# Graph attention in fp32: the cast of the one-hot rows a step earlier on ScalarE, and all eight heads weighed by VectorE

## What was changed

ScalarE's cast of the one-hot rows is moved from the middle of its step, 14 steps behind the step's first work, to the end of its step, 13 steps behind. ScalarE's weighing of the eighth head, its exponential for it, and the two semaphores that announced them go; VectorE's multiplication takes all eight heads. The lists of semaphores and their names are cut.

```diff
+LAG_ROWS = 13
 LAG_WEIGH = 14
 LAG_SUM = 15
 LAG_EVAC = 31
-SPLIT = 7
...
-        last_weight = sb("at_last_weight", [P, 2, TILES, HEADS - SPLIT])
...
-                gather_tiles(nc, pool, g.idx_kv, (weighed, weighed_too), fetch)
+                gather_tiles(nc, pool, g.idx_kv, (weighed,), fetch)
...
                         evacuate(n, 1, words, w)
 
-                    if now := at(LAG_WEIGH):
-                        n, slot, turn = now
-                        par, place = divmod(slot, DUOS)
-                        if place == 0:
-                            act.wait_ge(hot_in[par], 16 * turn + 16)
-                        need_summed(act, n - HRING + 1)
-                        act.copy(hot[:, slot % HRING].rearrange("p j e -> p (j e)"), hot8[:, par, place, :]).then_inc(h_cast, 1)
-
                     if now := at(LAG_EVAC // 2):
...
                         act.wait_ge(lowered, b + 1)
-                        act.activation(last_weight[:, par], scores[:, :, SPLIT:HEADS], ACT.Exp).then_inc(last_ready, 1)
                         need(act, merged, b - 1)
                         need(act, weighed, DUOS * b)
                         act.activation(fade[:, par, :], soft(FADE_AT, HEADS), ACT.Exp).then_inc(faded, 1)
                         act.activation(weight, scores, ACT.Exp).then_inc(weights_ready, 1)
 
-                    if now := at(LAG_WEIGH):
+                    if now := at(LAG_ROWS):
                         n, slot, turn = now
                         par, place = divmod(slot, DUOS)
                         if place == 0:
-                            act.wait_ge(last_ready, 2 * turn + par + 1)
-                        need_summed(act, n - WRING + 1)
-                        for j in range(2):
-                            d = act.activation(wv[:, slot % WRING, j, SPLIT * UHEAD:UROW], kv[:, 2 * slot + j, D + SPLIT * UHEAD:SLOT], ACT.Copy,
-                                               scale=last_weight[:, par, 2 * place + j])
-                        d.then_inc(weighed_too, 1)
+                            act.wait_ge(hot_in[par], 16 * turn + 16)
+                        need_summed(act, n - HRING + 1)
+                        act.copy(hot[:, slot % HRING].rearrange("p j e -> p (j e)"), hot8[:, par, place, :]).then_inc(h_cast, 1)
...
                         t.wait_ge(weighed, n + 1)
-                        t.wait_ge(weighed_too, n + 1)
                         t.wait_ge(h_cast, n + 1)
...
-                        v.tensor_tensor(wv[:, slot % WRING, :, 0:SPLIT * UHEAD].rearrange("p j (h e) -> p j h e", h=SPLIT),
-                                        weight[:, 2 * w:2 * w + 2, 0:SPLIT, None].to_broadcast([P, 2, SPLIT, UHEAD]),
-                                        kv[:, 2 * slot:2 * slot + 2, D:D + SPLIT * UHEAD].rearrange("p j (h e) -> p j h e", h=SPLIT),
+                        v.tensor_tensor(wv[:, slot % WRING].rearrange("p j (h e) -> p j h e", h=HEADS),
+                                        weight[:, 2 * w:2 * w + 2, :, None].to_broadcast([P, 2, HEADS, UHEAD]),
+                                        kv[:, 2 * slot:2 * slot + 2, D:SLOT].rearrange("p j (h e) -> p j h e", h=HEADS),
                                         ALU.mult).then_inc(weighed, 1)
```

More of the change, by code:

```diff
@@ L1521, in attention_edges @@
         hot_t_in = [sem(f"at_hot_t_in{b}") for b in range(2)]
-        (t_cast, h_cast, stepped, multiplied, scored, weighed, weighed_too, evacuated, cleared) = (
+        (t_cast, h_cast, stepped, multiplied, scored, weighed, evacuated, cleared) = (
             sem("at_t_cast"), sem("at_h_cast"), sem("at_stepped"), sem("at_multiplied"), sem("at_scored"),
-            sem("at_weighed"), sem("at_weighed_too"), sem("at_evacuated"), sem("at_cleared"))
-        (scores_turned, softened, ends_ready, crossed, tops_ready, lowered, faded, last_ready, weights_ready, merging, merged) = (
+            sem("at_weighed"), sem("at_evacuated"), sem("at_cleared"))
+        (scores_turned, softened, ends_ready, crossed, tops_ready, lowered, faded, weights_ready, merging, merged) = (
             sem("at_scores_turned"), sem("at_softened"), sem("at_ends_ready"), sem("at_crossed"),
             sem("at_tops_ready"), sem("at_lowered"), sem("at_faded"),
-            sem("at_last_ready"), sem("at_weights_ready"), sem("at_merging"), sem("at_merged"))
+            sem("at_weights_ready"), sem("at_merging"), sem("at_merged"))
         ps = g.ps
```

## The program it belongs to

```python
L, H, HD, D = (3, 8, 32, 256)
for l in range(L):
    Q, K, V = ...                                  # typed transforms of x, N x 8 x 32
    q_dst = Q[dst]
    kt = _typed_transform(K[src], W_E[l], edge_type)
    scores = jnp.sum(q_dst * kt, axis=-1) / scale * mu[l].T[edge_type]     # E x 8
    m = jax.ops.segment_max(scores, dst, num_segments=N)
    e = jnp.exp(scores - m[dst])
    s = jax.ops.segment_sum(e, dst, num_segments=N)
    w = e / (s[dst] + 1e-10)
    agg = jax.ops.segment_sum(V[src] * w[..., None], dst, num_segments=N)
    ...                                            # Wo, layer norms, feed-forward
```

## Where the time went without the edit

| | before |
|---|---|
| time, median of 3 runs | 6464.72 us (6462.47 to 6472.70) |
| profiled execution: time / span | 6467.54 / 6465.8 us |
| mean granted TensorE clock | 0.978 |
| TensorE matmul busy | 5332.7 us (82%) |
| VectorE busy | 4512.8 us (70%) |
| GpSimd busy | 3905.8 us (60%) |
| ScalarE busy | 3282.4 us (51%) |
| TensorE / VectorE / ScalarE / GpSimd busy in 4900 to 5900 us, inside the attention stage of the last layer | 842.44 / 830.08 / 651.33 / 726.95 us of 1000 |

### Profiler output for the unedited kernel

One profiled execution on the slowest core, in us unless ns is written; L12 is line 12 of the kernel. 1 busy time (PEld: TensorE's weight loads), 2 busy tenths in 40 slices (PEclk: granted clock), 3 DMA queues, 4 the chain that ended last, 5 costly groups with the idle time before them and its releaser, 6 DMA issues. The chain is left out here.

```text
span 6465.8 us, 126322 instructions
## 1 busy us (share of the span) xinstructions
PE 5332.7 (82%) x28010; PEld 4186.9 (65%) x28011; DVE 4512.8 (70%) x11030; ACT 3282.4 (51%) x10863; POOL 3905.8 (60%) x3826
## 2 busy tenths in 40 slices
PE   4566666797888888999888888889997888888997
PEld 4344444595666665888766666668895666666786
DVE  7533333457888887665588888866646888888697
ACT  0333333545666666223366666652244666666443
POOL 0777777456777775334577777733356777776343
PEclk9999999998999999999899999999999999999998
DMA  3444444578777776113887777731178777777111
GB/s 129 146 146 145 145 145 146 176 267 257 239 238 240 239 237 192 34 32 126 281 242 239 236 240 240 237 109 33 32 236 262 238 241 239 236 240 230 37 44 42
DMA packets 575033, 1166.25 MB, mean 180 GB/s; under 512 B 86615, under 2 KB 334127, under 8 KB 574751
## 3 DMA queue, kind: packets, MB, share of 16 engines
q0 software_dynamic: 239984, 774.78, 40.8%
q1 hardware_dynamic: 321359, 377.52, 17.4%
q10 hardware_dynamic: 13536, 12.33, 0.6%
HBM read 966.73 MB, written 204.00 MB: 181 GB/s over the span
## 5 line engine op out<-in xcount | busy, mean ns | idle before, releaser
L1629 POOL DMA_INDIRECT at_kv<-kv_table,idx_kv x1664 | 1587.6, 954 | 635.4 <-issue 415.9
L1645 ACT COPY sums<-ps x2499 | 951.9, 381 | 1106.5 <-PE ps L1742 1090.3
L1727 PE MATMUL ps<-at_wv,at_hot 128*128 128x264 f32 x3328 | 1015.0, 400 | 340.6 <-ACT at_hot L1662 236.1
L680 POOL DMA_INDIRECT gc_rows<-x_scaled,idx_x x832 | 792.0, 952 | 385.0 <-issue 247.7
L1629 POOL DMA_INDIRECT at_kv_last<-kv_table,idx_kv x832 | 793.9, 954 | 314.0 <-issue 218.9
L1727 PEld LDWEIGHTS ps<-at_wv,at_hot 128*128 128x128 f32 x3328 | 508.5, 189 | 604.0 <-issue 344.9
L1742 PE MATMUL ps<-sums,at_hot_t 128*128 x3328 | 872.3, 385 | 19.9 <-DVE at_prod L1811 13.3
L831 PE MATMUL ps<-gc_rows,gc_hot 128*128 128x256 f32 x1664 | 536.3, 418 | 244.5 <-DMA gc_rows<-x_scaled,idx_x 243.7
L1710 PE MATMUL ps<-zeros_b 128*128 128x264 bf16 x2508 | 692.6, 277 | 33.7 <-PEq L94 19.7
L1811 DVE TENSOR_TENSOR at_prod<-ps,at_kv 128x512 f32<-128x512 f32 x832 | 570.8, 686 | 184.5 <-PE ps L1742 125.4
L1742 PEld LDWEIGHTS ps<-sums,at_hot_t 128*128 128x128 f32 x3328 | 577.2, 193 | 178.1 <-ACT at_hot_t L1674 18.5
(11 more groups left out here) (409 smaller groups left out, 10789.9 us busy)
## 6 DMA issues: line engine op xcount, KB each, us to landing
kv_table<-pj_v_next SPq DMA_DIRECT2D x98, 396.0 KB, 3.4
kv_table<-pj_k_next SPq DMA_DIRECT2D x98, 384.0 KB, 2.7
at_hot_t<-hot_columns SPq DMA_DIRECT2D x104, 256.0 KB, 4.4
at_kv<-kv_table,idx_kv POOLq DMA_INDIRECT x1664, 3.7
at_hot<-hot_rows SPq DMA_DIRECT2D x104, 256.0 KB, 3.7
at_rec<-block_records SPq DMA_DIRECT2D x104, 226.0 KB, 3.6
kv_table<-pj_v SPq DMA_DIRECT2D x49, 396.0 KB, 3.2
kv_table<-pj_k SPq DMA_DIRECT2D x49, 384.0 KB, 2.6
```

The source lines that it names most:

```text
L680: nc.gpsimd.indirect_dma_start(g.gcn_rows[:, (2 * k + j) * D:(2 * k + j + 1) * D], None, g.xs_d, bass.IndirectOffsetOnAxis(index, 0)).then ...
L1629: nc.gpsimd.indirect_dma_start(kv[:, 2 * k + j, :], None, g.tab_d.rearrange("t n c -> (t n) c"), bass.IndirectOffsetOnAxis(index, 0)).then ...
L1645: act.copy(dest, source).then_inc(evacuated, 1)
L1727: mm = t.matmul(own[j], hot[:, slot % HRING, j, :], wv[:, slot % WRING, j, :], start=False, stop=True, skip_group_check=True)
```

## Timing with the edit

Change in run time: -0.10%.

| | before | after |
|---|---|---|
| time, median of 40 runs each | 6467.08 us (6459.94 to 6474.98) | 6461.17 us (6454.79 to 6466.46) |
| ratio after / before, 95% interval | | 0.9990 (0.9985 to 0.9995) |
| profiled execution: time / span | 6467.54 / 6465.8 us | 6458.32 / 6456.6 us |
| TensorE clock; matmul, VectorE, ScalarE, GpSimd busy | 0.978; 5332.7, 4512.8, 3282.4, 3905.8 us | 0.975; 5307.3, 4591.9, 2851.7, 3887.6 us |

The kernel is faster by 0.1%, about 6 us: beyond its interval, and within 0.2%. ScalarE lost 431 us of work, VectorE took 79 us, and the time hardly moved. Of all the runs told here one, of the kernel with the cast alone moved, fell into a slow state (6594.62 us at a granted clock of 0.910), and the ratio given for that kernel leaves it out.

The account below looks back on a forecast made before the run. TensorE was taken to set the pace, 2.62 us a step. VectorE's 12 to 23 us more, less 9 us for semaphores and a partly hidden chain, summed to about 7 us more: 6472 us, range 6435 to 6510.

Parts of the forecast that it names:

- The idle time blamed on the row cast is the word load: TensorE, before the summing matmul: 91 waits, 106.2 us, read as bank-word loading every fourth step; casting earlier saves none.
- The rival that these were true waits for the rows: TensorE's 106.2 us: earlier cast removes them in three layers, 319 us, giving 6146 us; faster by over 0.2% had 0.28.
- VectorE's longer multiplication costs 12 to 23 us: VectorE's weighing, 462 to 528 elements: 75 ns more, one or two on the path in each of 156 blocks.
- ScalarE's own saving lies off the path: Attention stages: the work ScalarE drops saves no time itself, as no TensorE wait is put down to its weighing.
- One semaphore wait fewer a step saves TensorE and GpSimd an estimated 9 us: Attention steps: one semaphore wait less, an estimated 0.03 us in two steps of a block, 9 us.
- VectorE's 0.16 us before a block's first weighing would go: Block start: dropping ScalarE's exponential brings weights earlier, removing VectorE's 0.16 us and hiding part of the longer chain.
- The cast's move adds nothing: ScalarE's cast of the rows: casting a step ahead should save none of TensorE's 91 waits, 106.2 us.

## Afterwards

### Why the prediction was wrong in its direction

The main cause of the measured outcome: before the change TensorE waited once in every block of eight steps for ScalarE to end its weighing of the eighth head, which made one step 2.30 instead of 1.98 us long. Taking that head away brings 27 to 30 us (a kernel in which nobody weighs it, and its output is left out, took 6442.46 us against 6469.74 before, ratio 0.9953), and VectorE's 66 more columns give back 22 to 24 us of them. The rest, about 6 us, is the measured 0.9990.

- **The idle time blamed on the row cast is the word load: right.** 106.2 us in 1000 stood against ScalarE's cast before; with the cast a step ahead 109.3 us stood there still. The trace's records show TensorE loading the bank words for 1.62 us every fourth step. The rival that these were true waits for the rows, 319 us less, did not come.
- **VectorE's longer multiplication costs 12 to 23 us: right in mechanism, at the upper edge in size.** It took 696 instead of 629 ns, 67 ns more (75 forecast), and 22 to 24 us came back when it was shortened again; about two of these lie on the path in a block (0.146 us between the crossed maxima and the second sum behind them). The Trainium skill, "VectorE: DVE Perf Modes", in its section on the TRN2 errata, gives (N + 151) / 0.96 ns for an fp32 tensor_tensor add. By it 66 columns more would be 69 ns, an estimate; the trace agrees with 67, though here two tensors are multiplied and one of them lies in PSUM.
- **"ScalarE's own saving lies off the path": this step failed.** It rested on the waits view, which puts no wait of TensorE down to the weighing. That view had the waits, as "issue": 138 on the weight loads, of which only about 94 are word loads. The other 44, one in a block, end 68 ns after ScalarE's weighing. There ScalarE starts its step when TensorE's step has ended, TensorE runs one step more, and the step behind that waits for the last instruction of ScalarE's. This loop over two steps ran 0.32 us longer than the same stretch of TensorE without the wait: 2.30 us before, 1.98 after. In 156 blocks that is 50 us; 27 to 30 us of it reach the time, as about 0.1 us a block is lost again by the next load of bank words and some 0.04 us behind the crossed maxima.
- **One semaphore wait fewer a step saves TensorE and GpSimd an estimated 9 us: not borne out.** The 0.03 us a step that it was worked out from stands in no row or run. TensorE still runs as many wait instructions, 1,248 before and after; the one that stood for two semaphores now stands for one. GpSimd runs 1,200 fewer, of 17 ns each, but no stretch of a block became shorter except the one that ScalarE's weighing had held up.
- **VectorE's 0.16 us before a block's first weighing would go: right.** It went to zero, but the two steps in which it lay, up to the end of the next word load, stayed at 5.40 to 5.43 us in all five kernels, so it is not what pays.
- **The cast's move adds nothing: right for the change, wrong for the cast by itself.** With the cast back in its old place in the changed kernel the ratio to the kernel before is 0.9990 again. Moved alone, with the head left on ScalarE, it brings 18 us (6454.35 us, ratio 0.9972), three times the whole change: the weighing ends 0.12 us earlier in ScalarE's step, and VectorE is not lengthened.

The Trainium skill, "Perfetto Trace Analysis", in its section on dependency chains, says that an instruction which waits on several engines may have semaphore instructions put in front of it. The trace agrees: TensorE's wait for ScalarE stands in such instructions, 821 ns long at the place shown, and not in the busy rows; the weight load behind them carries the wait for VectorE alone.

What stays open: the exponential of the eighth head and its weighing were not taken away one by one. That the weighing is what counted rests on the wait instructions, all 620 long ones of which end 42 to 45 ns after it, and on the cast's move, which shifted the weighing's end and TensorE's wait by the same 0.12 us. Why the next word load takes back about 0.1 us a block is not shown either.

### What to carry to other kernels

When a view puts an engine's idle time down to "issue", count the instances and set them against the known cause: 138 where the word load explains 94 means a second wait, and what ends tens of nanoseconds before each start names it. An engine that idles a third of its time, as ScalarE did here (651 of 1000 us busy), can still be on the path, if its step starts at the end of another engine's step and that engine waits for its last instruction; first move what nobody waits for behind what somebody does, which alone brought 18 us here. Moving work between engines pays the difference only: here about 30 us taken from one and 24 put on the other.

### What the runs showed that was not expected

Between two evacuations of which the second waits for the first, a cast of 0.41 us on ScalarE was nearly free: taking it out moved what follows by 0.11 us only (0.85 to 0.74 us from the first evacuation to the other cast, that of the transposed one-hots). And the name that the waits view gives an idle time can change from "issue" to a tile and back (109.3 and 107.3 us) with no change of the time.
